# Moving the second half of an expert unit behind the first product within a slot

## What was changed

In a slot with both halves, the second half moves from the slot's start to behind the first product, ahead of the values, on TensorE, VectorE and ScalarE alike. On ScalarE the copy of the turned rows (`columns`) also moves ahead of the exponentials, in every slot with a first half that turns rows. A slot with only a second half keeps its order.

```diff
 # TensorE
                     a, z = FIRST.get((g, n)), SECOND.get((g, n))
-                    def second_half():
-                        turn_h(z)
-                        if z:
-                            down(z - 1, projected)
-                        return outs_before(z)
-
-                    if a is not None and z is not None:
-                        youts = second_half()
                     if n < TURN and g + 1 < NG:
                         max_piece(g + 1, n, smp, MP * (g + 1) + n)
                     score_piece(g, n)
...
                             turn_rows(a + 1 - SU)
                         gate_up(a)
-                    elif z is not None:
-                        youts = second_half()
+                    if z is not None:
+                        turn_h(z)
+                        if z:
+                            down(z - 1, projected)
+                        youts = outs_before(z)
                     if n == 0 and g:
                         values(g - 1, NST - 1)
                     for st in values_at(n):
...
 # VectorE
-                    if a is not None and z is not None:
-                        low_part(z)
-                        after_second(z)
                     if n < TURN and g + 1 < NG:
                         reduce_piece(g + 1, n, smp)
...
                         silu_times_up(a)
-                    elif z is not None:
+                    if z is not None:
                         low_part(z)
                         after_second(z)
...
 # ScalarE
-                    if a is not None and z is not None:
-                        second_half(z)
+                    if a is not None and SU <= a + 1 < SU + UT:
+                        columns(a + 1 - SU)
                     exps(g, n)
                     if a is not None:
-                        if SU <= a + 1 < SU + UT:
-                            columns(a + 1 - SU)
                         gates(a)
-                    elif z is not None:
+                    if z is not None:
                         second_half(z)
```

## The program it belongs to

```python
x = L0_attn_x                       # (4, 1024, 256), float32
xn = _layernorm(x)
x = x + attention(xn) + experts(xn)

# attention: 16 heads of 16, causal
scores = jnp.where(causal, q @ k.T / sqrt(16), -inf)
out = softmax(scores) @ v           # then @ Wo + bo

# experts: 16, of which each token takes 4, and a shared one of twice the width
a = silu(x @ w_gate[e]) * (x @ w_up[e])          # 176 columns
y = sum over e of combine[:, e] * (a @ w_down[e])
y = y + (silu(x @ sw_gate) * (x @ sw_up)) @ sw_down
```

## The kernel as it stood

| what | before |
|---|---|
| median of 3 runs | 1180.7 us |
| the profiled execution's own time, its span | 1180.89 us, 1179.3 us |
| TensorE busy | 993.4 us (84%) |
| VectorE busy | 867.0 us (74%) |
| ScalarE busy | 654.7 us (56%) |
| GpSimd busy | 584.7 us (50%) |

### Its profile

The page is one execution under the profiler, slowest core; times in us unless marked ns, Lnnn a source line. Parts: engine busy times, 40 slices in busy tenths (PEclk is TensorE's granted clock), DMA queues, the critical chain, the costliest instruction groups (busy, mean ns, idle before and its releaser), DMA issues.

```text
span 1179.3 us, 26395 instructions
## 1 busy us (share of the span) xinstructions
PE 993.4 (84%) x8634; PEld 521.3 (44%) x8634; DVE 867.0 (74%) x1790; ACT 654.7 (56%) x1219; POOL 584.7 (50%) x529
## 2 busy tenths in 40 slices
PE   2877515999999898999999989998989898999875
PEld 1545302444444444554444445444444455444433
DVE  5888787878787777677868776777776767687443
ACT  4777600554545665556666755566666645666431
POOL 6433307777751565346666643465665625644000
PEclk9888855999999999999999999999999999999888
DMA  5998827223232435354545443545353526353602
GB/s 168 284 280 280 249 63 222 70 67 100 71 104 89 91 66 112 55 110 74 110 77 107 85 90 56 109 71 113 62 122 55 121 41 124 55 103 56 142 1 36
DMA packets 99484, 126.41 MB, mean 107 GB/s; under 512 B 24873, under 2 KB 83514, under 8 KB 98834
## 3 DMA queue, kind: packets, MB, share of 16 engines
q0 software_dynamic: 41632, 60.79, 28.1%
q1 hardware_dynamic: 57730, 63.99, 18.1%
HBM read 71.63 MB, written 57.80 MB: 110 GB/s over the span
## 4 chain that ended last, share of the span: by engine, by line
PE 59%; DVE 14%; issue 7%; ACT 3%; DMA 1%; SPq 1%; POOL 0%; ACTq 0%; DVEq 0%
PE gup L1231 12%; PE pvp L1154 12%; PE outs L1258 10%; DVE part L1324 8%; PE smp L1110 6%; PE turn L1243 5%; PE stp L1135 4%; PE outs L1161 4%; PE turn L1201 3%; DVE sg L1376 1%; PE smp L1093 1%; DVE hf L1381 1%; DMA Qs<-nm 1%; DVE probs L1423 1%; ACT probs L1494 1%
## 5 line engine op out<-in xcount | busy, mean ns | idle before, releaser
L1494 ACT ACTIVATE probs<-stp 128x1024 f32<-128x1024 f32 (+1 forms) x320 | 300.4, 939 | 270.7 <-PE stp L1135 261.0
L1324 DVE TENSOR_REDUCE part<-smp 128x2 f32<-128x256 f32 (+2 forms) x372 | 345.8, 951 | 48.6 <-PE smp L1093 29.8
L1231 PE MATMUL gup<-gu_w,XC 128*128 (+1 forms) x1152 | 210.4, 319 | 13.8 <-DVE hf L1381 13.2
L952 POOL DMA_INDIRECT XG<-xrow_d,slots x144 | 147.8, 1026 | 75.9 <-issue 39.6
L959 POOL DMA_INDIRECT out<-Y,slots x72 | 118.0, 1639 | 127.2 <-ACT Y L1527 95.8
L1258 PE MATMUL outs<-dn_w,h 88*128 (+1 forms) x1248 | 180.2, 276 | 0.1
L959 POOL DMA_INDIRECT acc_d<-Y,slots x72 | 115.7, 1607 | 119.2 <-ACT Y L1527 100.0
L1154 PE MATMUL pvp<-probs,Vs 128*32 128x512 f32 (+3 forms) x1536 | 165.8, 504 | 0.8 <-DVE probs L1423 0.7
L941 POOL DMA_INDIRECT slot_d<-entry,slot_i x128 | 127.9, 1000 | 42.4 <-issue 42.4
L1110 PE MATMUL smp<-Ks,Qs 48*128 48x128 f16 (+2 forms) x744 | 111.7, 338 | 37.2 <-DVE part L1324 19.6
L1386 DVE TENSOR_TENSOR h<-turn,h 88x256 f16<-88x256 f32 x208 | 86.6, 416 | 73.5 <-ACT h L1506 73.2
(11 more groups left out here) (174 smaller groups left out, 1140.9 us busy)
## 6 DMA issues: line engine op xcount, KB each, us to landing
rb<-rsum_d SPq DMA_DIRECT2D x60, 128.0 KB
Ks<-k_d SPq DMA_DIRECT2D x96, 64.0 KB
Qs<-q_d SPq DMA_DIRECT2D x96, 64.0 KB
v_d<-V SPq DMA_DIRECT2D x8, 544.0 KB, 4.9
Vs<-v_d SPq DMA_DIRECT2D x16, 272.0 KB, 3.3
acc_d<-YA SPq DMA_DIRECT2D x1, 4224.0 KB
X<-L_attn_x POOLq DMA_DIRECT2D x8, 512.0 KB, 4.8
xrow_d<-XR SPq DMA_DIRECT2D x8, 512.0 KB, 4.9
```

The lines of the kernel that those rows point to most:

```text
L952: pool.indirect_dma_start(XG[:, q].rearrange("p a c t -> p (a c t)"), None, s.xrow_d, bass.IndirectOffsetOnAxis(ap=slots[:, r, 0:1], axis= ...
L1231: last = pe.matmul(gup[:, 0:2 * I], columns[:, a, h], weights_of(s.gu_w, e, b, h, slice(0, 2 * I)), start=n == 0, stop=n == 5)
L1324: last = dve.tensor_reduce(part[:, g % 2, k0 // CH, :, j, t], banks[:, :, col:col + w], AX.X, ALU.max)
L1494: act.activation(to, of, ACT.Exp, scale=float(DK) ** -0.5 / QS ** 2).then_inc(exp_done, 1)
```

## Forecast, written ahead of the run

TensorE was taken to bound the stretch, with only its idle time able to move. From 1180.7 us, 15 us of waits saved and 10 us lost gave about 1176 us, range 1158 to 1198 us.

## Timing with the edit

Change in run time: -0.83%.

| what | before | after |
|---|---|---|
| median of 10 runs each | 1185.56 us (1180.1 to 1188.59) | 1174.97 us (1169.82 to 1179.1) |
| ratio after to before, 95% interval | | 0.9917 [0.9892, 0.9943] |
| profiled execution, its span | 1180.89 us, 1179.3 us | 1174.84 us, 1173.2 us |
| TensorE busy | 993.4 us | 984.3 us |

The kernel takes 0.83% less, some 10 us.

A forecast was written before the change was run, and what follows sets the result against it.

The forecast's parts named there:

- 15 us of waits saved and 10 lost: TensorE: some 9 of 12.9 us before the columns' turn and half of 12.8 before the rows saved; 10 lost in routed slots.
- The change removes no instruction, so only its idle time can move: TensorE, 240 to 1100 us: only its idle time, some 70 of the 860 us, was said to be able to move.
- the prediction's rows: Profile rows the prediction cited: TensorE from 400 to 700 us, busy 275.36 of 300 us at granted clock 0.99.
- The wait before the turn of the gated columns: TensorE between two turns: maxima, scores, rows and first product now lie between, so some 9 of 12.9 us go.
- The wait before the turned rows: TensorE: about half of 12.8 us goes, as values often stand between a turn of columns and the next of rows.
- a loop of turned rows, early copy, exponentials, tanh and low part: Turned rows to next turned rows: about 3.5 us against TensorE's 2.8; 0.7 us in some 15 slots, 10 us lost.
- The early copy of the rows: ScalarE copies turned rows (0.59 us) ahead of the exponentials (1.02 us), lengthening the loop; part of the 10 us lost.

## Review

### Why the prediction was right, and which of its steps failed

The time and the range held: 1176 us was forecast, 1158 to 1198, and 1174.97 was measured, a gain of 0.83% and so within 1%. That the two agree to 1 us is luck. The forecast gain was 4.7 us, and some 10 were measured; the forecast started from 1180.7 us, the median of three runs, where ten runs give 1185.56. And the sum, 15 us of waits saved and 10 lost, left out the half clock, the largest term of what happened, and put the 10 us lost on a wait that fell.

- **The main cause of the gain.** TensorE spends less time at the half clock (1.2 GHz, granted clock 0.50). By the mean granted clock of each run, an estimate, the kernel before lost 76 us there (34 runs, clock 0.936) and the changed one 61 (12 runs, 0.948), while the rest of the span stayed at 1111 and 1112 us. The rest hides two opposite parts. With the new order (the second half behind the first product) in the slots of the first shared units alone (the shared expert's, whose rows need no turn) the kernel took 0.9957 of the time before, 5.1 us less: the clock stayed (0.934, 2 us more lost), the rest fell by 9 us. With it in the routed and last slots alone it took 0.9953, 5.6 us less: the loss at the half clock fell by 16 us, and the rest grew by 11. Together the two make the 0.9917 of the whole change.
- **In the shared slots it is running time and short waits.** At full clock TensorE ran 154.7 to 155.9 us there in the three profiles with the old order, and 149.4 to 151.4 in the four with the new one; the gaps between its work fell from about 16 us to 12 to 15. Six matmuls of the first product take 1.00 us to the start of the values, which use parts of the array, and 0.91 to the start of the turn, which uses it whole; the program passes between the two kinds 852 times before and 628 times after. With the values put back in between (726 passages) TensorE's busy time rose by 3.8 us, and the shared groups ran 151.9 us where the change had 149.8. The Trainium skill, page "TensorEngine Tiling (Array Packing)", section "Key Properties", says that "Changing tiling mode (not just tile) drains the TensorE"; the 0.09 us between 1.00 and 0.91 agree. The 48 first products of these groups took 49.0 us to the start of the next product before and 44.5 after (gaps left out, at full clock), most of the fall in running time.
- **In the routed slots it is long stops, and the half clock behind them.** The change puts a second half on TensorE between a first product and the next maxima, so VectorE has the gated columns done before these maxima begin. At one such place VectorE's normalisation starts 0.14 us behind the start of the maxima where it started 0.91 behind it, and the stop of TensorE that follows lasts 1.50 us where it lasted 2.29. Stops of 1.2 us and more in the twelve later groups fell from 17.0 to 7.3 us (in second profiles of these slots, 18.9 us with the old order and 9.4 with the new one). After five of nine such stops before, and two of five after, TensorE ran at the half clock for some 3.4 us, and this loss fell from 9.4 to 3.4 us in the profiles. The Trainium skill, page "TensorE: Matmul & The Clock Gate", section "What's actually happening", says that the gate is set by how busy the engine has been recently; the falls behind stops agree. That such stops cost by themselves was shown without the change: with one VectorE copy moved a slot later, the kernel before took 0.9851 of its time, and its granted clock rose from 0.936 to 0.947.
- **"The change removes no instruction, so only its idle time can move" failed.** Running time moved too: down by 6.0 us in the first three groups of 20 slots, those of the shared units (155.8 to 149.8), up by 3.9 in the twelve groups behind them (649.3 to 653.2). In these the first products gained as in the shared ones (144 of them, counted in the same way: 147.7 to 139.1 us), but the down products took it back (121.5 to 130.6 us in 148 and 149 recorded); why they take longer, no run shows. And the half clock behind a stop was in no term of the sum, though the clock in the prediction's rows was 0.99 and not 1.00.
- **The turns.** The wait before the turn of the gated columns was forecast to lose 9 of 12.9 us; it lost 10.6. That step was right, in place and size. The wait before the turned rows was to halve from 12.8 us; it fell to 9.5 only. The fall of the first product's wait from 13.6 to 8.1 us was not forecast.
- **The loss was of the right size at the wrong place.** Ten us were put on a loop of turned rows, early copy, exponentials, tanh and low part, and gaps and running time of the twelve later groups did grow by 10 (705.2 to 715.5 us). But the wait that this loop would lengthen, that of the rows, fell. The short waits grew by 16.6 us in the twelve groups, and 10.3 of these are the load of the next expert's number (0.30 us on TensorE's sequencer, the part that issues its instructions), which now often stands bare between a down product and the maxima (5.5 to 15.8 us). With the load moved up behind the first product that wait went to nothing, and others grew so much that the kernel took 1.0026 of the time before.
- **The early copy of the rows** was counted as a cost. It costs, but it is needed: with the exponentials first again the turn of the columns waited 26.8 us for the copy, and the kernel took 0.9960.
- **What the first two profiles hid.** In them the twelve later groups are 4.3 us longer after the change than before (719.0 and 714.7), while the runs say that the routed slots gain. The profile of the kernel before had a clock of 0.942; over 34 further runs of it the mean is 0.936, which is some 8 us more at the half clock. A second profile of the old order in these groups took 721.9 us, with 17.1 us lost there.
- **Open.** The loss at the half clock by the runs' clocks is that of the whole span and not split by stretch; that its fall lies behind the stops of the routed slots rests on the profiles and on the two kernels that have the new order in one kind of slot each. The 34 runs of the kernel before that have a clock were taken beside the experiments, with medians of 1188.5 and 1189.5 us and not 1185.56, so 15 us saved at the half clock is a high estimate for the runs in which the change gained 10.

### What to carry to other kernels

Before ordering the work of a busy TensorE, list its stops by length and look at the granted clock behind each: a stop of 1.4 to 2.8 us in an otherwise full stretch was often followed here by some 3.4 us at the half clock, which lose another 1.7 us, so breaking up one row of VectorE work (1.28 + 0.68 + 1.21 us) was worth at least as much here as reordering three engines. Judge such a loss by the granted clock of many runs and not by one profile. Put products on the whole array next to each other, and those on parts of it next to each other: it was worth 0.09 us for each first product here. Look for sequencer work such as a register load, and put it where TensorE has long work queued ahead.

### What the runs showed of the hardware that was not expected

- The clock does not fall after each stop of the same length. In the kernel after, a stop of 1.50 us at 753.04 kept the full clock; one of 1.41 us at 813.51 was followed by a granted clock of 0.56 and 0.58 in two stretches of 2 us:

```profile
813.51 0.39 PE L1110 MATMUL smp<-Ks,Qs 48*128 48x128 f16 x4 [1.41 <-DVE part L1319]
```

```profile
812.00:814.00 2.00, 0.59 (x15) 0.41 (x14) 1.78 (x3) 0.78 (x3) 1.70 (x2) 1.00 0.23 13
814.00:816.00 2.00, 2.00 (x15) 1.17 (x10) 1.29 (x2) 1.13 (x2) 1.70 (x2) 0.56 0.61 122
816.00:818.00 2.00, 2.00 (x11) 0.20 (x8) 0.67 (x2) 0.69 (x2) 1.38 (x2) 0.58 0.54 64
```

- By this the loss at the half clock in the same twelve groups of the same old program was 9.4 us in one profile and 17.1 in another. A difference of 10 us between two single profiles of this kernel says little about their orders.
- A register load of 0.30 us on TensorE's sequencer left the array idle for 0.38 us where it followed a down product with register-addressed weights: from the start of the down product to that of the maxima it took 1.34 us in the median of the twelve routed groups, 0.88 before the change, and 0.92 with the load moved up.
